# One block for the last feed-forward layer: down products beside the choice of slots, then spread, weigh and up chunk by chunk

**Trace summary.** How to read it: one execution, slowest core, us unless ns; L and a number is a source line. 1 busy time by engine, 2 the same in 40 slices (tenths; PEclk the granted TensorE clock), 3 DMA queues, 4 the chain that set the end, 5 groups by cost and what they waited for, 6 DMA issues and landing times. The chain is left out here.

```text
span 4297.7 us, 49457 instructions
## 1 busy us (share of the span) xinstructions
PE 3401.4 (79%) x18289; PEld 2170.2 (50%) x18289; DVE 2078.9 (48%) x4553; ACT 1146.9 (27%) x2199; POOL 401.3 (9%) x381
## 2 busy tenths in 40 slices
PE   4778689678869967887986778798595888877888
PEld 3364555436455544645454455544593454454545
DVE  3655445465545546555555654554113435344353
ACT  1413125141223414122341312243131213112121
POOL 0010101010010101001010100101102000010100
PEclk9888899888889978898997979899797998989989
DMA  4000100200010010001001000100682110102011
GB/s 163 13 13 21 63 11 1 86 13 13 21 63 11 17 70 13 13 20 63 11 28 59 13 13 23 61 10 33 246 306 97 51 41 7 78 8 84 8 51 38
DMA packets 53212, 209.27 MB, mean 49 GB/s; under 512 B 4977, under 2 KB 37617, under 8 KB 41329
## 3 DMA queue, kind: packets, MB, share of 16 engines
q1 hardware_dynamic: 48128, 198.85, 12.5%
q0 software_dynamic: 1536, 4.20, 0.3%
q10 hardware_dynamic: 3312, 3.02, 0.2%
HBM read 186.89 MB, written 19.16 MB: 48 GB/s over the span
## 5 line engine op out<-in xcount | busy, mean ns | idle before, releaser
L643 DVE TENSOR_REDUCE nmax<-psum 128x1 f32<-128x512 f32 (+3 forms) x768 | 392.2, 553 | 135.6 <-PE psum L579 91.5
L685 ACT ACTIVATE probs<-psum 128x1024 f32<-128x1024 f32 (+3 forms) x384 | 304.4, 814 | 431.0 <-PE psum L607 290.0
L108 PE MATMUL psum<-select 128*128 128x512 f32 x1016 | 280.2, 431 | 82.9 <-PEq L120 82.9
L574 PE MATMUL psum<-ks,qs 64*128 64x512 f32 (+3 forms) x768 | 211.1, 546 | 139.5 <-DVE nmax L643 123.5
L108 PEld LDWEIGHTS psum<-select 128*128 128x128 f32 x1016 | 205.3, 208 | 156.9 <-issue 113.3
L316 ACT ACTIVATE xc<-psum 128x256 f32<-128x256 f32 x152 | 54.5, 389 | 790.1 <-PE psum L309 790.1
L265 POOL TENSOR_SCALAR rstd<-mean_var 128x4 f32<-128x4 f32 x48 | 10.9, 228 | 2491.5 <-DVE mean_var L290 2491.5
L574 PEld LDWEIGHTS psum<-ks,qs 64*128 64x128 f32 x768 | 89.0, 227 | 290.2 <-DVE nmax L643 269.5
L1490 ACT ACTIVATE exps<-exps,nmax 128x512 f32<-128x512 f32 x256 | 183.4, 717 | 71.4 <-DVE nmax L1436 71.0
L1436 DVE CUSTOM_DVE_ANT_0 exps<-psum,mrows 128x512 f32<-128x512 f32 x256 | 166.1, 689 | 67.9 <-PE psum L1383 64.6
L602 PE MATMUL psum<-qs,ks 64*128 64x512 f32 (+3 forms) x768 | 165.0, 435 | 7.8 <-ACT probs L685 7.8
(11 more groups left out here) (371 smaller groups left out, 6700.9 us busy)
## 6 DMA issues: line engine op xcount, KB each, us to landing
arena<-in_w SPq DMA_DIRECT2D x23, 1028.0 KB, 5.0
arena<-in_w SPq DMA_DIRECT2D x23, 1024.0 KB, 5.2
arena<-in_pack_L_ffn SPq DMA_DIRECT2D x4, 5184.5 KB, 15.5
arena<-in_pack_L_xattn SPq DMA_DIRECT2D x4, 4744.0 KB, 13.9
arena<-in_pack_L_ffn SPq DMA_DIRECT2D x4, 4120.0 KB, 13.1
arena<-in_pack_L_attn SPq DMA_DIRECT2D x5, 2432.0 KB, 9.2
arena<-in_pack_L_attn SPq DMA_DIRECT2D x9, 1280.0 KB, 5.5
arena<-ternary SPq DMA_DIRECT2D x4, 2056.0 KB, 7.8
```

The source lines that it names most:

```text
L108: pe.matmul(self.psum[:, bank, :], self.select[:, 0, :], self.select[:, 0:BANK // P, :], start=True, stop=True)
L574: mm = pe.matmul(net.psum[:, bank_of(s + j), 0:w], qs[half, p, qt * P:(qt + 1) * P], ks[half, p, 0:w], start=True, stop=not causal)
L643: dve.tensor_reduce(nmax[:, p, qt, n % 2:n % 2 + 1], net.psum[:, bank_of(s), 0:w], AX.X, ALU.max, negate=True).then_inc(row_read, 1)
L685: act.activation(probs[:, n % buffers, :, lo:T], net.psum[:, first:first + 2, lo:T], ACT.Exp, scale=scale)\
```

**Starting point.**

| | us |
|---|---|
| runs of the kernel before, median | 4298.7 (4296.89 to 4308.47, three runs) |
| the profiled execution, in all | 4299.54 |
| its span in the profile | 4297.7 |
| its mean granted clock of TensorE | 0.888 of full speed |

**Reference program.**

```python
def _L3_ffn_ref(x, hasher_w, keys, values_down, values_up, scale):
    h = jnp.einsum('btd,pd->btp', x, hasher_w)            # 32 features
    sim = jnp.einsum('btp,np->btn', h, keys)              # 64 slots
    vals, idx = jax.lax.top_k(sim, TOP_K)                 # 4 of them
    w = jax.nn.softmax(vals, axis=-1)
    out = jnp.zeros_like(x)
    for k in range(TOP_K):
        ik = idx[..., k]
        vd, vu = values_down[ik], values_up[ik]
        proj = jax.nn.silu(jnp.einsum('btd,btdp->btp', x, vd))
        out = out + jnp.einsum('btp,btpd->btd', proj, vu) * w[..., k:k + 1]
    return x + out * scale
...
    x = x + _L3_ffn_ref(_layernorm(x, axis=-1), ...)
```

**Change tried.**

`L3_ffn` becomes one block. The hash, the similarity products and the transposes move into it; the 36 products of `keep_warm` go. TensorE's list is now: hash, down product of chunk 0, similarity, down products of chunks 1 to 11, transposes of the gates, down product 12, and then for each chunk n its spread product, one of the three down products that are left (for n = 0, 1, 2), and from n = 2 on the up products of chunk n - 2; the last two chunks' up products end the list. Down products go through four banks (0 to 3), spreads through two (4 and 5), and the up products of all chunks sum up in banks 6 and 7, two token tiles in each, over the whole list. ScalarE copies `hc`, then all of `sim` in one instruction, takes silu of each chunk into `hidden` (which holds all 16), with the exponential between chunks 2 and 3. VectorE weighs `hidden` in place. The four closing operations stand in the same block, and wait for two tiles at a time.

```diff
+    chunks, depth, turn_at, exp_at = SLOTS * SLOTD // P, 4, 12, 3
-        products(net, [Product("act", SLOTD, T, summed([(W["hash"][:, c * SLOTD:(c + 1) * SLOTD], xc[:, c, :]) for c in range(NC)]),
-                               hc[:, 0, :], COPY)])
-        products(net, [Product("act", P, SLOTS, summed([(hc[:, 0, t * P:(t + 1) * P], W["keys"][0:SLOTD, :])]), sim[:, t, :], COPY)
-                       for t in range(NT)])
...
+            def output(t):
+                return net.psum[:, 6 + t // 2, t % 2 * D:(t % 2 + 1) * D]
+
+            @block.tensor
+            def _(pe):
+                def down(n):
+                    if n >= depth:
+                        pe.wait_ge(silu_done, n - depth + 1)
+                    for c in range(NC):
+                        at = c * SLOTS * SLOTD + n * P
+                        mm = pe.matmul(net.psum[:, n % depth, :], W["down"][:, at:at + P], xc[:, c, :], start=c == 0, stop=c == NC - 1)
+                    mm.then_inc(down_done, 1)
+
+                def spread_gates(n):
+                    if n >= 2:
+                        pe.wait_ge(weighed, n - 1)
+                    pe.matmul(net.psum[:, 4 + n % 2, :], spread[:, n * P:(n + 1) * P], gate_c[:, :],
+                              start=True, stop=True).then_inc(spread_done, 1)
+
+                def up(n):
+                    pe.wait_ge(weighed, n + 1)
+                    for t in range(NT):
+                        mm = pe.matmul(output(t), hidden[:, n, t * P:(t + 1) * P], W["up"][:, n * D:(n + 1) * D],
+                                       start=n == 0 and t % 2 == 0, stop=n == chunks - 1 and t % 2 == 1, skip_group_check=True)
+                        if n == chunks - 1:
+                            mm.then_inc(out_done, 1)
+
...
+                down(0)
+                pe.wait_ge(hash_copied, 1)
...
+                for n in range(1, turn_at):
+                    down(n)
+                pe.wait_ge(ready, 1)
...
+                down(turn_at)
+                pe.wait_ge(gates_copied, 1)
+                pe.wait_ge(split_done, 1)
+                for n in range(chunks):
+                    spread_gates(n)
+                    if turn_at + 1 + n < chunks:
+                        down(turn_at + 1 + n)
+                    if n >= 2:
+                        up(n - 2)
+                up(chunks - 2)
+                up(chunks - 1)
+
+            @block.gpsimd
+            def _(pool):
+                pool.tensor_copy(spread[:, :], W["spread"]).then_inc(split_done, 1)
+                pool.tensor_tensor(x[:, :, :], x[:, :, :], xn[:, :, :], ALU.add).then_inc(normed_added, 1)
+
+            @block.scalar
+            def _(act):
...
+                for n in range(chunks):
+                    if n == exp_at:
+                        act.wait_ge(shifted, 1)
+                        act.activation(e[:, :, :], e[:, :, :], ACT.Exp).then_inc(exped, 1)
+                    act.wait_ge(down_done, n + 1)
+                    act.activation(hidden[:, n, :], net.psum[:, n % depth, :], ACT.Silu).then_inc(silu_done, 1)
...
+                for c in range(chunks):
+                    dve.wait_ge(silu_done, c + 1)
+                    dve.wait_ge(spread_done, c + 1)
+                    dve.tensor_tensor(hidden[:, c, :], hidden[:, c, :], net.psum[:, 4 + c % 2, :], ALU.mult).then_inc(weighed, 1)
+                dve.wait_ge(normed_added, 1)
+                for t in range(NT):
+                    dve.wait_ge(out_done, t // 2 * 2 + 2)
+                    dve.scalar_tensor_tensor(out=x[:, t, :], in0=output(t), scalar=W["scale"], in1=x[:, t, :], op0=ALU.mult, op1=ALU.add)
-                net.keep_warm(pe, 3 * WARM_ROUTER)
...
```

More of the change, by code:

```diff
@@ L1971, in L3_ffn @@
         parts, gate_c, spread = sb("parts", [P, NT, 2, SLOTS]), sb("gate_c", [P, T], F32R), sb("spread", [P, SLOTS * SLOTD], F32R)
[L1972 to L1975 removed]
+        hidden = sb("hidden", [P, chunks, T])
@@ L1976, in L3_ffn @@
         with net.block() as (block, sem):
-            step, shifted, exped, ready, turned_done = (sem("step"), sem("values - max"), sem("exp"), sem("gates"),
-                                                        sem("gates transposed"))
-            spread_done = sem("the matrix that spreads the gates")
+            hashed, hash_copied, sim_done, sim_copied = sem("hash"), sem("hash copied"), sem("similarity"), sem("similarity copied")
+            step, shifted, exped, ready = sem("step"), sem("values - max"), sem("exp"), sem("gates")
@@ new lines, in L3_ffn @@
+            turned_done, gates_copied, split_done = sem("gates transposed"), sem("gates copied"), sem("the matrix that spreads the gates")
+            down_done, silu_done, spread_done, weighed = sem("down product"), sem("silu"), sem("gates spread"), sem("weighed")
+            normed_added, out_done = sem("normalised x added"), sem("output product")
+            def output(t):
[21 more added lines that the diff above has]
+                            mm.then_inc(out_done, 1)
+                for c in range(NC):
+                    mm = pe.matmul(net.psum[0:SLOTD, 4, :], W["hash"][:, c * SLOTD:(c + 1) * SLOTD], xc[:, c, :], start=c == 0, stop=c == NC - 1)
+                mm.then_inc(hashed, 1)
+                down(0)
+                pe.wait_ge(hash_copied, 1)
+                for t in range(NT):
+                    mm = pe.matmul(net.psum[:, 5, t * SLOTS:(t + 1) * SLOTS], hc[:, t * P:(t + 1) * P], W["keys"][0:SLOTD, :],
+                                   start=True, stop=True)
+                mm.then_inc(sim_done, 1)
+                for n in range(1, turn_at):
+                    down(n)
+                pe.wait_ge(ready, 1)
+                for t in range(NT):
+                    mm = pe.transpose(net.psum[:, 6, t * P:(t + 1) * P], parts[:, t, :, :].rearrange("p i s -> p (i s)"), net.ident)
+                mm.then_inc(turned_done, 1)
+                down(turn_at)
[9 more added lines that the diff above has]
+                up(chunks - 1)
@@ L2005, in _ @@
                     if i:
-                        ins = dve.tensor_tensor(gate[:, :, :], gate[:, :, :], hit[:, :, :], ALU.add)
-                        then(ins)
+                        then(dve.tensor_tensor(gate[:, :, :], gate[:, :, :], hit[:, :, :], ALU.add))
                 then(dve.tensor_copy(parts[:, :, 0, :].bitcast(F32R), gate[:, :, :]))
@@ L2010, in _ @@
                 dve.wait_ge(turned_done, 1)
[L2011 to L2023, removed]
@@ L2025, in _ @@
-            @block.tensor
-            def _(pe):
-                net.keep_warm(pe, 3 * WARM_ROUTER)
-                pe.wait_ge(ready, 1)
-                for t in range(NT):
[L2030 to L2068, removed]
+                dve.tensor_copy(gate_c[:, :], net.psum[:, 6, :]).then_inc(gates_copied, 1)
+                for c in range(chunks):
+                    dve.wait_ge(silu_done, c + 1)
+                    dve.wait_ge(spread_done, c + 1)
+                    dve.tensor_tensor(hidden[:, c, :], hidden[:, c, :], net.psum[:, 4 + c % 2, :], ALU.mult).then_inc(weighed, 1)
```

7 lines of the change are left out of this document (6 added, 1 removed).

**Forecast.** No engine bounds the whole; the stage's serial prelude, chunk loop, up products and `stt` take 80.2 per batch. The new terms sum to 65.0: 15.2 less, 60.8 for four batches, giving 4238, range 4225 to 4258.

**After the run.** Change in run time: -1.6%.

The changed kernel takes 4230.34 us (median of four runs, 4225.44 to 4232.04) against 4297.8 for the kernel before (four runs, 4289.92 to 4308.47). The ratio is 0.984, with a 95% interval of 0.9823 to 0.9857: 1.6% faster, 67 us. The profiled execution took 4229.89 in all, its span is 4228.2, 69.5 less than the span before.

What follows compares the result with a forecast made beforehand.

Steps and rivals of the forecast that it cites:

- The selection is covered: Choice of slots on VectorE beside eleven down products: ready at 14.4 after the similarity products, 4.5 before the cover ends.
- the credit that the sum left out: Subtraction into `e`, 2.13 before beside GpSimd's addition, which would now be past; set against up to 2.6 of delay.
- Waits that are met cost nothing: TensorE's waits for `weighed` before spreads and up products: taken as 0, with 7.2 per batch kept for the range.
- The first rival: Each met wait holds back the next weight load by 0.24: 28.8 in all, 4267, or half, 4252; chance 0.08.
- Lead: From a spread to its up product stand two up groups and a spread, 3.7, against a need of about 1.6.
- The fourth rival: With no up group behind each spread, TensorE waits 1.6 per chunk: 102 in all, 4340; no chance of its own.
- Its other half: With only one up group between a spread and its up products, the need of 1.6 still fits.
- The third rival: Spread and up products at 1.2 GHz: 31.2 more per batch, 4363; chance 0.04 slower, 0.03 no change for about half.
- Sum of one execution: Hash 1.72, chunks 31.15, similarity 1.07, transposes 0.66, up products 27.49, end 1.41, half clock 1.5: 65.0, against 80.2 before.
- the 63.5 to 66.5 that were to show it: Sign in the profile after: time from the hash to the last `stt` in each batch.
- the stretch at the hash: Half-clock stretch at the start of the stage: one at 1.5 per batch; none would be 0, two 3.0.
- the clock in other layers: Half-clock stretches of other layers fall elsewhere when this stage is shorter: 10 either way, from earlier runs differing by 11.6.

Runs made afterwards that it cites:

- no lead: The changed kernel with the up products of chunk n right behind its spread, with no group of up products between: 4289.81 in all, ratio 0.9976.
- one group between: The changed kernel with one group of up products, in place of two, between a spread and the up products that need it: 4232.12, one execution.
- The half without interleaving: Kernel before with down products beside the choice of slots, spread and weigh in that block, up products in their own block: 4267.78, ratio 0.9928.
- the kernel with the other end of the layer: Changed kernel with 15 warm-up products ahead, last two chunks' up products tile by tile, fourth tile in bank 0: 4227.1, ratio 0.9838.
- Two halves: Against the kernel before: down products beside the choice of slots without interleaving, 4267.78; chunks interleaved with the choice of slots ahead, 4294.4.

**Why the prediction was right.**

The forecast was 4238, range 4225 to 4258; measured 4230.34. Counted from the profiled executions, 4238.7 was forecast and 4229.89 came: some 3.3 of the 8.8 between them lie in the layer, the others nearly all in code that the change doesn't touch. Step by step:

- **The selection is covered: right.** `parts` was ready 12.4 after the first of the eleven down products, against 14.4 counted; the difference is the subtraction into `e`, 0.18 now and 2.13 in the earlier trace rows, the credit that the sum left out. GpSimd's addition had ended before it, at 4164.39. The exponential made VectorE wait 2.81, against up to 2.6 counted. The cover ran to 4183.79, 19.0 against 18.9. The transposes after four products show the cause by taking the cover away.
- **Waits that are met cost nothing: right.** A chunk takes 1.953, with two met waits in it, against 1.947 in the loop before, so 0.006 more a chunk. The first rival, 0.24 for each wait, is out.
- **Lead: right.** A need of about 1.6 was counted; with no lead 1.12 a chunk is lost, since of the need of 1.42 (0.68 from the spread to the weighing, 0.69, 0.05) the spread's own 0.23 is work anyway; that would be 1.19. The fourth rival priced a missing lead at 1.6 in each of 16 chunks, 102 in all and 4340. That was too high: 14.6 a batch came, 58 in all, and 4289.81, because three chunks have a down product there and the others lose 1.12. Its other half was right: one group between was enough.
- **The third rival, half clock in the last part: out.** 59.00 busy of 59.00 us at 1.00. The section of the Trainium skill that the prediction names ("TensorE: Matmul & The Clock Gate", section "A second HAM failure mode: psum-queue depth-cycling") tells of gaps between groups of products, and this loop cycles through two banks without any. The kernel without lead has such gaps, 0.85 in each of 13 chunks, and stayed at 1.00, so there the trace doesn't agree. The half without interleaving is nearer to it: spreads alone follow the weighing through two banks, and the clock was at 0.50 when the up products began. That was one fall, not a back and forth.
- **Sum of one execution: right but for the clock.** 65.0 was forecast, 63.5 of it without a half-clock stretch; measured is 63.39 without and 65.04 with one, so two of the four batches came out 0.1 below the 63.5 to 66.5 that were to show it. The term that was mis-sized is the stretch at the hash: 1.5 was taken in every batch, since both batches that were read had one. It costs 1.65, but it came in two of four batches of the profiled execution, in none of the next, and in 12 of 40 over all. That is 0.5 a batch in place of 1.5, some 4 us in all. Before, the first batch had its stretch elsewhere, at the first down product, behind idle time that the change has removed, so for such a batch the rows gave no stretch that would stand at the hash.
- **The rest, 5.4 us of span elsewhere.** It was in the range (10 either way for the clock in other layers) and not in the sum. Where it lies can be read: the layer after this one, L3_attn of the next batch, takes from one start of its layer normalisation to the next layer's 3651.01 - 3533.63 = 117.38 before and 3632.67 - 3517.21 = 115.46 after. The code is the same. Its rows, before and then after:

```profile
3533.63 1.41 DVE L287 BATCH_NORM_STATS2 stats<-x 128x6 f32<-128x256 f32 x4 [6.76 <-PEq L120]
...
3651.01 1.41 DVE L287 BATCH_NORM_STATS2 stats<-x 128x6 f32<-128x256 f32 x4 [0.30 <-PEq L120]
```

```profile
3517.21 1.41 DVE L287 BATCH_NORM_STATS2 stats<-x 128x6 f32<-128x256 f32 x4 [7.16 <-PEq L120]
...
3632.67 1.41 DVE L287 BATCH_NORM_STATS2 stats<-x 128x6 f32<-128x256 f32 x4 [0.30 <-PEq L120]
```

Two stretches in each, with the granted clock, before and then after:

```profile
3561.60:3565.60 4.00, 3.37 (x8) 2.72 (x9) 2.44 (x4) 1.63 (x3) 1.11 (x2) 0.50 0.00 0
3565.60:3569.60 4.00, 4.00 (x14) 3.13 (x14) 2.26 (x3) 1.71 (x4) 0.00 (x0) 0.72 0.00 0
```

```profile
3545.20:3549.20 4.00, 3.38 (x8) 2.73 (x9) 2.43 (x4) 1.68 (x3) 1.10 (x2) 0.58 0.00 0
3549.20:3553.20 4.00, 4.00 (x19) 3.22 (x19) 3.03 (x5) 2.38 (x5) 0.00 (x0) 0.99 0.00 0
```

At the same place in the same code the clock is back to full earlier, and 19 products fit where 14 did. Two of the three batches that follow an execution of the layer had this (115.46, 115.56), the third not (117.21). A further 1.6 is the first batch's hash, which starts at 3443.29 against 3444.86, before the first changed instruction has run. The second execution of the changed kernel has 117.23, 115.17 and 115.63 in these three batches, and the kernel with the other end of the layer 117.30, 117.48 and 117.51. So these 5.4 us come and go from execution to execution; in the one place read here they go with the clock, and they are not shown to be a gain of the change.

**What to carry to other kernels.**

Where one engine chooses and another could work, look for products that need nothing of the choice, and count the cover in time: here 12.3 us of need against 1.72 a product decided whether the gain was all there (eight products, or eleven) or half gone (three). A chain through another engine that is taken apart into stages needs a lead of one group that is longer than the chain's turn (1.42 against 1.72): with it the waits are free, without it they take back nearly everything. Two halves of such a change can be worth 30 and 4 alone and 67 together, so price the whole order and not its parts.

**What the runs showed of the hardware that was not expected.**

- The clock level at one place differs from one execution of the same program to the next: in the changed kernel the hash was at half clock in two batches, 1.65 us each, and then in none, and L3_attn took 115.46 us or 117.23 in the batch behind the first.
- A two-bank cycle with 0.85 idle in each of 13 chunks stayed at a granted clock of 1.00, and a thin run of spreads of 0.23, each waiting for a weighing, saw it fall (0.67 from 4224.00 to 4230.20, 0.50 behind it). What tells the two apart these runs don't show.
- A change of ScalarE's function table cost its row and no more: silu ends at 4169.14, the load starts at 4169.15 and takes 1.28, the exponential starts at 4170.45. The Trainium skill ("ScalarE: Activation LUTs", section "What ACT_TABLE_LOAD costs") gives the same 1283 ns for the load and adds a drain of about 1380 ns to every switch. No such drain stands in these rows.
